# Two expert stages of a decoder: how rows are put in expert order

## What was changed

`XS`, its zero fill, the 32 stores and the number column go. Instead:

- ScalarE stores `xn` in token order to DRAM (`XN`), four stores of 512 KB, while routing goes on.
- VectorE splits each choice's slot into tile and place, and writes one-hot marks in bfloat16 (39 tiles: three operations of 128x1248; 128 places: two of 128x2048). They overlay `xn`.
- TensorE multiplies them: 32 matmuls of 128x78, summed in one bank, give for each tile and place the row and block that it holds. From this VectorE makes `source` and `dest` for all tiles at once.
- GpSimd gathers each tile with one indirect load from `XN`, four tiles ahead; the result stores stay.
- l0f: the table stands after key unit 40, and ScalarE issues the stores of the early key halves (SyncE did, behind the weight loads). l1f: the counting matmuls stand after the first shared tile's up, the table after the fourth's, and VectorE's slot work is cut in pieces between the first shared products.

```diff
-        sp.dma_start(G.XS.rearrange(...), G.zeros[...].to_broadcast([P, NT, D + 1])).then_inc(G.xs_zeroed, 16)
...
-        scatter(row1, 0)
-        scatter(row1, 1)
-        for half in range(2):
-            pool.wait_ge(scattered[half], 16 * NB // 2)
...
-            scatter(row2, half)
+        pool.wait_ge(rows_stored, 16 * NG)
+        pool.wait_ge(indices_ready, 1)
+        def gather(k):
+            past(pool, xt2_done, k - NX + 1)
+            if keys and k == 0:
+                pool.wait_ge(kk_stored[0], 16 * EARLY // 2)
+            nc.gpsimd.indirect_dma_start(X[k % NX][:, :], None, G.XN[:, :], bass.IndirectOffsetOnAxis(source[:, k:k + 1], 0))\
+                .then_inc(x_loaded[k % NX], 16)
+        for k in range(NX):
+            gather(k)
         for k in range(NT):
             pool.wait_ge(y_ready, k + 1)
-            pool.wait_ge(dest_ready, k + 1)
             nc.gpsimd.indirect_dma_start(G.YT[:, :], ..., Y[k % NY][:, :], None).then_inc(y_stored[k % NY], 16)
+            if k + NX < NT:
+                gather(k + NX)
...
+        def slot_table():
+            for k in range(NC):
+                if k % (NC // 2) == 0:
+                    pe.wait_ge(marked, 1 + k // (NC // 2))
+                ins = nc.tensor.matmul(psC[:, 0:2 * NT], places[:, k * P:(k + 1) * P], marks[:, k * 2 * NT:(k + 1) * 2 * NT],
+                                       start=(k == 0), stop=(k == NC - 1))
+            ins.then_inc(table_done, 1)
...
-            for n in range(8):
+            for n in range(10):
                 key_unit(n)
-        count()
-        if keys:
-            for n in range(8, EARLY * HU):
+            count()
+            for n in range(10, 40):
+                key_unit(n)
+            slot_table()
+            for n in range(40, EARLY * HU):
                 key_unit(n)
...
+            if shared and n == 0:
+                count()
+            if shared and n == 3:
+                slot_table()
...
+            if b % GB == GB - 1:
+                act.wait_ge(xn_ready, b + 1)
+                nc.scalar.dma_start(G.XN[g * GT:(g + 1) * GT, :]..., xn[...]...).then_inc(rows_stored, 16)
...
+                if n % HU == HU - 1:
+                    act.wait_ge(kk_taken, n + 1)
+                    nc.scalar.dma_start(key_half(half), halves[half]...).then_inc(kk_stored[half % 2], 16)
...
+        if shared:
+            product(0)
+        find_slots()
+        if shared:
+            product(1)
+            take_y(0)
+        mark_tiles()
+        mark_places(0)
+        if shared:
+            product(2)
+            take_y(1)
+        mark_places(1)
+        if shared:
+            product(3)
+            take_y(2)
+        find_rows()
+        find_offsets()
```

More of the change, by code:

```diff
@@ L189, in setup @@
     R = Region(nc, "setup")
-    s_load, s_step, s_pool, s_zero = [R.sem(f"x{g}_loaded") for g in range(NG)], R.sem("dve_step"), R.sem("pool_step"), R.sem("zeros_ready")
+    s_load, s_step, s_pool = [R.sem(f"x{g}_loaded") for g in range(NG)], R.sem("dve_step"), R.sem("pool_step")
     st6 = R.sb("st6", [P, 6 * NB])
@@ L201, in _ @@
         sp.dma_start(G.ctxT[:, :], A["ctxT"]).then_inc(G.context_loaded, 16)
-        sp.wait_ge(s_zero, 1)
-        sp.dma_start(G.XS.rearrange("(t p) d -> p t d", p=P), G.zeros[:, :].unsqueeze(1).to_broadcast([P, NT, D + 1])).then_inc(G.xs_zeroed, 16)
         if not G.ahead:
@@ L209, in _ @@
         step = Step(pool, s_pool)
-        nc.gpsimd.memset(G.zeros[:, :], 0.0).then_inc(s_zero, 1)
+        step.sig(nc.gpsimd.memset(G.zeros[:, :], 0.0))
         step.sig(nc.gpsimd.memset(G.ident[:, :], 0.0))
@@ L1193, in experts @@
     W = R.sb("W", [P, n_experts * WE])
-    D1 = D + 1
-    xn = R.sb("xn", [P, NB * D1])
-    ids = xn[:, :].rearrange("p (b d) -> p b d", d=D1)[:, :, D]
+    xn = R.sb("xn", [P, NB * D])
     NXT = NB if shared else 2
@@ L1203, in experts @@
         "prob", "t1", "t2", "oh1", "oh2", "hot", "slot", "first", "counts"))
-    m1, m2, key, w1, w2, s1, s2 = (R.sb(n, [P, NB]) for n in ("m1", "m2", "key", "w1", "w2", "s1", "s2"))
-    row1, row2 = R.sb("row1", [P, NB], U32), R.sb("row2", [P, NB], U32)
+    m1, m2, key, w1, w2 = (R.sb(n, [P, NB]) for n in ("m1", "m2", "key", "w1", "w2"))
+    NC = 2 * NB
+    slots, tile_at = R.sb("slots", [P, NC]), R.sb("tile_at", [P, NC])
+    tile_of, place_of, choice_no = (R.sb(n, [P, NC], BF16) for n in ("tile_of", "place_of", "choice_no"))
+    place_no, tile_no = R.sb("place_no", [P, P], BF16), R.sb("tile_no", [P, NT], BF16)
+    row_no, held, entry, source = R.sb("row_no", [P, 1]), R.sb("held", [P, NT]), R.sb("entry", [P, NT]), R.sb("source", [P, NT], U32)
     order, tiles, ends, base = (R.sb(n, [P, E]) for n in ("order", "tiles", "ends", "base"))
@@ L1211, in experts @@
     NX, NY = 4, 4
-    rows_in_out = R.sb("rows_in_out", [P, NX * D1 + NY * D])
-    X = [rows_in_out[:, i * D1:(i + 1) * D1] for i in range(NX)]
-    Y = [rows_in_out[:, NX * D1 + i * D:NX * D1 + (i + 1) * D] for i in range(NY)]
+    rows_in_out = R.sb("rows_in_out", [P, (NX + NY) * D])
+    X = [rows_in_out[:, i * D:(i + 1) * D] for i in range(NX)]
+    Y = [rows_in_out[:, (NX + i) * D:(NX + i + 1) * D] for i in range(NY)]
+    scratch = xn[:, :].bitcast(BF16)
+    places, marks, in_tile = scratch[:, 0:NC * P], scratch[:, NC * P:NC * (P + 2 * NT)], scratch[:, NC * (P + 2 * NT):NC * (P + 3 * NT)]
     dest, spare, below = R.sb("dest", [P, NT], U32), R.sb("spare", [P, NT]), R.sb("below", [P, 1])
@@ L1225, in experts @@
     std_ready, xn_ready, xt_done, xT_ready, r_done = (R.sem(n) for n in ("std_ready", "xn_ready", "xT_done", "xT_ready", "router_done"))
-    const_ready, shifted, e_ready, chosen, c_done, rows_ready, offset_ready = (R.sem(n) for n in (
-        "constants_ready", "logits_shifted", "prob_ready", "chosen", "counts_done", "rows_ready", "offsets_ready"))
-    scattered, ids_ready, second_ids, dest_ready = [R.sem(f"rows_scattered{i}") for i in range(2)], R.sem("ids_ready"), R.sem("second_ids_ready"), R.sem("destinations_ready")
+    const_ready, shifted, e_ready, chosen, c_done, offset_ready = (R.sem(n) for n in (
+        "constants_ready", "logits_shifted", "prob_ready", "chosen", "counts_done", "offsets_ready"))
+    rows_stored, marked, table_done, indices_ready = (R.sem(n) for n in ("rows_stored", "slots_marked", "slot_table_done", "indices_ready"))
     x_loaded = [R.sem(f"X{i}_loaded") for i in range(NX)]
@@ L1253, in experts, with key_half @@
     NALL = NS + NT
+    def key_half(n):
+        return G.KD[n // 2].rearrange("p (b h m) -> p b h m", b=GB, h=2)[:, :, n % 2, :]
     @block.sync
@@ L1269, in store_keys @@
             sp.wait_ge(kk_taken, (n + 1) * HU)
-            half = G.KD[n // 2].rearrange("p (b h m) -> p b h m", b=GB, h=2)[:, :, n % 2, :]
+            half = key_half(n)
             sp.dma_start(half, halves[n].rearrange("p (b m) -> p b m", b=GB)).then_inc(kk_stored[n % 2], 16)
@@ L1276, in load_values @@
                 sp.dma_start(wv[g], A["l3x_Wv" + ("", "_ip", "_ap")[g]]).then_inc(vw_loaded, 16)
-        if keys:
[L1279 to L1293, removed]
         if values and not keys:
             sp.wait_ge(xt_done, NB)
+            sp.wait_ge(rows_stored, 16 * NG)
             sp.wait_ge(u_done, NS)
             load_values()
-        for k in range(NX, NT):
-            load(k)
         if keys:
@@ L1330, in _ @@
         nc.gpsimd.memset(first[:, :].rearrange("p (e b) -> p e b", e=E)[:, :, 0:1], 0.0).then_inc(const_ready, 1)
[L1331 to L1338, removed]
-        scatter(row1, 0)
-        scatter(row1, 1)
-        for half in range(2):
-            pool.wait_ge(scattered[half], 16 * NB // 2)
-            own = ids[:, half * NB // 2:(half + 1) * NB // 2]
-            nc.gpsimd.tensor_scalar(own, own, float(TK), 1.0, ALU.add, ALU.mult).then_inc(second_ids, 1)
-            pool.wait_ge(second_ids, half + 1)
-            scatter(row2, half)
+        for k in range(NC):
+            nc.gpsimd.memset(choice_no[:, k:k + 1], float(k)).then_inc(const_ready, 1)
+        pool.wait_ge(rows_stored, 16 * NG)
[8 more added lines that the diff above has]
+            gather(k)
         for k in range(NT):
             pool.wait_ge(y_ready, k + 1)
-            pool.wait_ge(dest_ready, k + 1)
             nc.gpsimd.indirect_dma_start(G.YT[:, :], bass.IndirectOffsetOnAxis(dest[:, k:k + 1], 0), Y[k % NY][:, :], None)\
                 .then_inc(y_stored[k % NY], 16)
+            if k + NX < NT:
+                gather(k + NX)
         for i in range(NY):
@@ L1373, in transpose_x @@
             for c in range(DC):
-                ins = nc.tensor.transpose(psX[b % 2][:, c * P:(c + 1) * P], xn[:, b * D1 + c * P:b * D1 + (c + 1) * P], G.ident[:, :])
+                ins = nc.tensor.transpose(psX[b % 2][:, c * P:(c + 1) * P], xn[:, b * D + c * P:b * D + (c + 1) * P], G.ident[:, :])
             ins.then_inc(xt_done, 1)
@@ L1525, in _ @@
```

(110 more changed lines are left out.)

## The computation

```python
xf = layernorm(x).reshape(2048, 256)
p = softmax(xf @ router.T)          # l1f: sigmoid(xf @ router.T + bias)
top_w, top_i = top_k(p, 2); top_w /= top_w.sum(-1)
for e in range(8):                  # of the tokens that chose e
    y[e] = (silu(xf @ gate[e]) * (xf @ up[e])) @ down[e]
x += sum over the two choices of top_w * y[choice]     # l1f: + shared expert(xf)
```

## Baseline

| what | before |
|---|---|
| median of 3 runs | 2635.93 us (2628.0 to 2639.41) |
| the profiled execution | 2629.26 us, its span 2627.5 us |
| TensorE matmul busy | 2313.8 us, 88% |
| VectorE, ScalarE, GpSimd busy | 1448.2, 1147.5, 792.1 us |
| l0f: routing begins / first key unit / first gate / keys again after the tiles | 310.5 / 330.4 / 421.5 / about 640 us |
| l1f: routing begins / first shared tile / first matmul for values after the tiles | 1143.6 / 1169.4 / 1510.5 us |
| l1f: up matmuls of two undisturbed tiles begin | 1182.53 and 1188.13 us: 5.60 us a tile |
| l0f 360 to 380, 380 to 400 us: TensorE busy, granted clock | 11.13 and 12.69 of 20 us, 0.50 and 0.56 of full speed |
| l1f 1200 to 1220 us: TensorE busy, granted clock | 7.74 of 20 us, 0.58 of full speed |
| l0f, l1f 440 to 460, 1240 to 1260 us: TensorE busy, clock | 20.00 of 20 us both, 1.00 both |
| zero fill of `XS` | 2 times 5011.5 KB, 27.9 us to landing |

### Its profile

One profiled execution on the slowest core, in us unless ns is written; L12 is line 12 of the kernel. 1 busy time (PEld: TensorE's weight loads), 2 busy tenths in 40 slices (PEclk: granted clock), 3 DMA queues, 4 the chain that ended last, 5 costly groups with the idle time before them and its releaser, 6 DMA issues. The chain is left out here.

```text
span 2627.5 us, 46195 instructions
## 1 busy us (share of the span) xinstructions
PE 2313.8 (88%) x16760; PEld 1721.0 (65%) x16760; DVE 1448.2 (55%) x3024; ACT 1147.5 (44%) x2827; POOL 792.1 (30%) x945
## 2 busy tenths in 40 slices
PE   7979769999798798977999979999879998899965
PEld 5867656666476696764666647888646556788742
DVE  5767511222466586751222245666567576688858
ACT  4468523222477563521222233333366365444435
POOL 4656340111255442113011112222211010354355
PEclk9999769999899899978999989999989999999988
DMA  6000262111500300051211150000010001677810
GB/s 186 2 1 2 103 250 83 45 47 51 214 2 2 99 2 1 2 227 63 87 47 45 35 225 1 1 1 1 33 65 1 1 1 45 201 210 210 239 40 33
DMA packets 119126, 190.65 MB, mean 73 GB/s; under 512 B 60599, under 2 KB 88375, under 8 KB 113914
## 3 DMA queue, kind: packets, MB, share of 16 engines
q1 hardware_dynamic: 109786, 160.65, 19.1%
q0 software_dynamic: 9120, 27.04, 2.9%
HBM read 110.39 MB, written 77.27 MB: 71 GB/s over the span
## 5 line engine op out<-in xcount | busy, mean ns | idle before, releaser
L2108 POOL TENSOR_TENSOR l2a_Pn<-l2a_Pn,l2a_rden 128x1024 f32<-128x1024 f32 x32 | 60.1, 1900 | 294.7 <-DVE l2a_rden L2350 294.7
L1678 DVE TENSOR_TENSOR l1f_work<-l1f_work,l1f_psU 128x512 f32<-128x512 f32 x55 | 37.8, 687 | 191.5 <-PE l1f_psU L1426 166.5
L1533 ACT ACTIVATE l1f_work<-l1f_psG 128x512 f32<-128x512 f32 x55 | 32.9, 598 | 207.7 <-PE l1f_psG L1419 182.8
L1442 PE MATMUL l1f_psY<-l1f_W,l1f_hT 128*128 (+1 forms) x440 | 106.1, 385 | 15.8 <-issue 14.9
L3873 POOL TENSOR_TENSOR l3x_Pn<-l3x_Pn,l3x_fac 128x616 f32<-128x616 f32 (+2 forms) x96 | 70.5, 763 | 149.5 <-DVE l3x_fac L3952 140.5
L1351 POOL DMA_INDIRECT results_by_token<-l1f_rows_in_out,l1f_dest x39 | 37.5, 962 | 257.6 <-DVE l1f_rows_in_out L1689 257.6
L1351 POOL DMA_INDIRECT results_by_token<-l0f_rows_in_out,l0f_dest x39 | 37.5, 962 | 228.9 <-DVE l0f_rows_in_out L1689 228.9
L1442 PEld LDWEIGHTS l1f_psY<-l1f_W,l1f_hT 128*128 128x128 f32 x440 | 81.4, 193 | 32.8 <-issue 22.9
L1678 DVE TENSOR_TENSOR l0f_work<-l0f_work,l0f_psU 128x512 f32<-128x512 f32 x39 | 26.8, 687 | 128.0 <-PE l0f_psU L1426 122.1
L885 ACT ACTIVATE l1a_att_Pn<-l1a_att_psS,l1a_att_nmx 128x128 f32<-128x128 f32 x256 | 92.1, 422 | 1.7 <-DVE l1a_att_nmx L1004 1.7
L885 ACT ACTIVATE l0x_Pn<-l0x_psS,l0x_nmx 128x128 f32<-128x128 f32 x256 | 92.1, 422 | 0.9 <-DVE l0x_nmx L1004 0.9
(11 more groups left out here) (797 smaller groups left out, 7042.9 us busy)
## 6 DMA issues: line engine op xcount, KB each, us to landing
relative_rows<-l3x_ext SPq DMA_DIRECT2D x32, 516.0 KB, 6.1
l1f_W<-in_l1f_w SPq DMA_DIRECT2D x9, 1536.0 KB, 6.6
l0f_W<-in_l0f_w SPq DMA_DIRECT2D x8, 1536.0 KB
cumulative_rows<-l3x_cum SPq DMA_DIRECT2D x32, 384.0 KB, 3.3
rows_by_expert<-zeros SPq DMA_DIRECT2D x2, 5011.5 KB, 27.9
l3x_K<-keys SPq DMA_DIRECT2D x16, 512.0 KB, 5.8
l3x_rel<-relative_rows SPq DMA_DIRECT2D x32, 231.0 KB, 4.2
values<-l1f_W SPq DMA_DIRECT2D x11, 512.0 KB
```

Source lines behind the costliest of these rows:

```text
L1442: ins = nc.tensor.matmul(psY[:, 0:D], hT[n % 2][:, j * P:(j + 1) * P], weights(n, 2 * DC * F + j * D, D), start=(j == 0), stop=(j == FC - 1))
L1533: nc.scalar.activation(sg[n % 2], psG[:, :], ACT.Silu).then_inc(sg_ready, 1)
L1678: nc.vector.tensor_tensor(h[n % 2], sg[n % 2], psU[:, :], ALU.mult).then_inc(h_ready, 1)
L2108: nc.gpsimd.tensor_tensor(part, part, rden[b % 2][:, 8 * u:8 * u + 8].unsqueeze(2).to_broadcast([P, 8, P]), ALU.mult)\
```

## Timing with the edit

Run time went up by 2.1%.

The changed kernel is slower: 2687.91 us median of 8 runs (2680.63 to 2689.62) against 2632.43 us (2626.04 to 2639.41) before, ratio 1.0207, 95% interval 1.019 to 1.0225. The profiled execution's span is 2688.0 us against 2627.5 us, 60.5 us more.

| part of the trace, us | before | after | difference |
|---|---|---|---|
| l0f, first normalised block to first result copied | 309.9 to 433.5: 123.6 | 309.2 to 405.4: 96.2 | -27.4 |
| l0f, first to last result copied (38 tiles on) | 433.5 to 651.6: 218.1 | 405.4 to 671.2: 265.8 | +47.7 |
| l1f, first normalised block to first result copied | 1142.8 to 1291.7: 148.9 | 1162.5 to 1300.9: 138.4 | -10.5 |
| l1f, first to last result copied (38 tiles on) | 1291.7 to 1509.8: 218.1 | 1300.9 to 1566.1: 265.2 | +47.1 |

What follows compares the result with a forecast made beforehand. Bound: the burst of 32 row stores before routed tiles, TensorE after. Gains of 31 us (l0f), 19 us (l1f) and 0 to 2 us (zero fills), about 51 us, take 2636 to 2585 us; range 2566 to 2610 us.

Steps and rivals of the forecast that it cites:

- TensorE busy without a break once tiles run, at 5.60 us a tile: In both stages' routed-tile loops, TensorE was said to work without pause at 5.60 us a tile, unaffected by the change.
- The named way to the other side: Tile loop: gathers issued behind result stores on GpSimd arrive 1 us late on 78 tiles, giving 2663 us; slower 0.04.
- l0f's head 31 us shorter: l0f before its first gate: without store-related stalls, the first gate comes near 390 us instead of 421.53 us, 31 us earlier.
- l1f's head 19 us shorter: l1f before routed tiles: 20 us lost in the burst regained, less table matmuls and VectorE's marks, 19 us net.
- the hold-up of a product by VectorE's marks: l1f among shared tiles: VectorE's marks, about 8 us of work, delay a product and cost some 3 us.
- The burst of stores cost 20 us in l1f: l1f's shared tiles: two successive ups begin 25.80 us apart instead of 5.60; the 20 us lost go with the burst.
- Table matmuls 3 us a stage: Ahead of the routed tiles in l0f and l1f: the table's 32 matmuls add 3 us in each stage.
- The zero fills 0 to 2 us: Zero fills, dropped by the change: they gate nothing visible, so removing them gains 0 to 2 us.

## Afterwards

### Why the prediction was wrong

The prediction said 2585 us, 51 us faster; the kernel took 2687.91 us against 2632.43 us. **The main cause is the order of GpSimd's instructions in the tile loop: the gather of the tile four ahead is issued behind the store of the present result, so it starts only when that result is there. A tile then takes 6.99 us where it took 5.74 us, 95 us over the 76 further tiles of both stages.** With the gather moved ahead of the wait for the result, and nothing else altered, the cycle was 5.74 us again and the kernel took 2596.05 us, 0.9855 (0.9825 to 0.9884) of the time before.

- *TensorE busy without a break once tiles run, at 5.60 us a tile, and "the change leaves that alone":* this is the step that failed. Four buffers looked like four tiles of lead. Before, SyncE loaded a tile as soon as the old rows in its buffer had been transposed. Now the load waits for that tile's result, which comes three tiles later in TensorE's order, and its rows are wanted within the next tile. What is left of the lead is a closed chain: copy to store 0.70 us, store to gather 1.29, gather to transposes 2.84, to down 0.27, to the next copy 1.96, together 7.06 us, longer than TensorE's 5.74 us of work (the 5.60 us of the forecast is a shared tile, without the transposes of rows). The trace of before could have shown it: copy to store 0.70 us, indirect stores 1.29 us apart in the burst, 2.0 us from the issue of a tile's load to its landing, and 2.15 us from transposes to the next copy make an estimate of 6.1 us, already over 5.74. Most of the loss needs both parts of the order: with the gather still behind the wait for the result, but ahead of its store, a tile took 5.855 us and the kernel 2607.08 us (one run).
- *The named way to the other side:* gathers late by 1 us a tile, since each is issued behind a result store, 2663 us, chance 0.04. That is what happened, with 1.26 us on each of 76 tiles. The mechanism was named and its price was a fifth too low; the chance had no sum behind it, because the chain was not added up.
- The gather's own latency is not the fault. The Trainium skill, "DMA: Bandwidth & Descriptors", section "Anatomy of one DMA — SWDGE (gpsimd) path", gives a DMA issued from GpSimd about 2.0 us and its bytes at 436 GB/s, an estimate of 2.3 us for 128 KB. The trace has more, 2.8 us from issue to landing (median of l0f's 39 gathers); in the tile of the chain, transposes began 2.84 us after the gather's issue began. The same gathers, issued ahead of the wait for the result, kept no tile waiting.
- *l0f's head 31 us shorter:* 27.4 us by the rows (first block to first result 123.6 to 96.2 us), near the forecast of a burst of row stores gone and key stores no longer held up by weight loads, but only the first came true. The waits in the burst of row stores, 16.2 us of TensorE's time, are gone, the first tile's rows keep it waiting 1.9 us where it was 6.0, and from 360 to 400 us the granted clock is 0.85 and 1.00 of full speed where it was 0.50 and 0.56. The wait for the key stores was 4.7 us and is 7.3 us. No run put back l0f's burst alone.
- *l1f's head 19 us shorter:* 10.5 us. The mis-sized term is the hold-up of a product by VectorE's marks, put at 3 us: TensorE waited 10.7 us. The marks take 8.0 us, as estimated (though 0.44 us for 273 columns would make 12.6 us of their 7840), but they write over the normalised rows, and waited 10.5 us until those were stored. A row store of 512 KB took 26.3 us (l1f) and 29.0 us (l0f) beside 12 MB of weight loads, and 2.9 and 4.7 us when the weights were held back, which removed the 10.7 us wait.
- The Trainium skill, on the same page, section "Queues, rings and completion order", says that each DMA engine goes round-robin, by packets, between the queues that have work; so a second issuing queue gets a share and no engine of its own. The trace agrees that there was no lane of its own for the row stores: 2.9 us alone, 26.3 us beside the weights.
- *The burst of stores cost 20 us in l1f:* the gain was real. With 32 indirect stores put back into l1f among its shared tiles, the kernel (gather moved ahead) took 2630.15 us, 34 us more, 31 of them in that stretch.
- *Table matmuls 3 us a stage:* 1.34 us in l0f, 1.99 us in l1f. *The zero fills 0 to 2 us:* the first changed stage began at 309.9 us with them and at 309.2 to 311.7 us in the five kernels without, so no gain is seen.

So the gains were about 38 us of the 51 forecast, and the loop took back 95. With the loop mended, 36 us were left: 2596.05 us.

### What to carry to other kernels

When loads move to an engine that also issues the stores, count the lead not in buffers but from the last instruction ahead of the load in that engine's order: a prefetch that stands behind a result's wait and its store has only the lead that is left from there on, however many buffers there are. Add the chain from result to result through that order and compare it with the busy engine's own cycle; if it is longer, the loop runs at the chain. And where memory can be used again only when its data is stored, try that store ahead of bulk loads that nobody wants yet: here it made one stage's head 14 us shorter, and the other's 4 us longer, because other stores then met the loads.

### What the runs showed of the hardware

A run of back-to-back indirect stores from GpSimd held up engines that had no part in it. In the kernel with the gather moved ahead, 32 such stores of 128 KB were added among l1f's shared tiles (one every 1.27 us, DMA engines 30% busy, 105 GB/s; one run). ScalarE began work up to 19 us after its input was ready, first some 16 us into the burst; VectorE was idle 15.1 us before one product, and TensorE idled 8.0 and 16.2 us. The granted clock, 1.00 of full speed from 1190 to 1200 us, was 0.83 and 0.57 in the next two stretches of 20 us, with TensorE busy 7.65 and 7.39 us of each. The last waits ended 3 to 4 us after GpSimd's queue moved its last packet, some 10 us after the burst's last issue. The kernel before shows the same in l1f: its last such wait, 19.3 us of VectorE's, ended at 1218.30 us, within 1.3 us of the queue's last packet. In the tile loop, with one store and one gather each 5.74 us, nothing of the kind appears. Why the engines start late is not shown: the profile sees no releaser for these waits, no weights and no instructions were being moved at the time, and the DMA engines were mostly idle in that run.
